# Moving the output head behind the cached values' products in each attention slot

### What is the reference?

```python
kc = k_cache[block_table].reshape(bsz, L, HK, D)
vc = v_cache[block_table].reshape(bsz, L, HK, D)
k_all = jnp.concatenate([kc, k], axis=1)
v_all = jnp.concatenate([vc, v], axis=1)
scores = jnp.einsum('bqhd,bkhd->bhqk', q, k_all) * SCALE
scores = jnp.where(valid[:, None, None, :], scores, -1e+30)
probs = jax.nn.softmax(scores, axis=-1)
o = jnp.einsum('bhqk,bkhd->bqhd', probs, v_all)
return jnp.einsum('bse,de->bsd', o.reshape(bsz, seqlen, HQ * D), Wo)
```

### What does the change do?

The output head's call is moved two statements down, so that it follows the values and precedes the next turns. Nothing else is altered.

```diff
             for n in range(ALL_PAIRS):
                 if n + 2 < ALL_PAIRS:
                     scores(n + 2)
-                if n >= OUT_LAG:
-                    output((n - OUT_LAG) // PAIRS, (n - OUT_LAG) % PAIRS)
                 if n % HKH == 1 and n > HKH:
                     own_values(n // HKH - 1)
                 values(n)
+                if n >= OUT_LAG:
+                    output((n - OUT_LAG) // PAIRS, (n - OUT_LAG) % PAIRS)
                 if n + 1 < ALL_PAIRS:
                     turn_probs(n + 1)
```

### What did one profiled run look like?

The page is one execution under the profiler, slowest core; times in us unless marked ns, Lnnn a source line. Parts: engine busy times, 40 slices in busy tenths (PEclk is TensorE's granted clock), DMA queues, the critical chain, the costliest instruction groups (busy, mean ns, idle before and its releaser), DMA issues.

```text
span 1443.7 us, 29802 instructions
## 1 busy us (share of the span) xinstructions
PE 1420.0 (98%) x8638; PEld 1249.4 (87%) x8638; DVE 1090.2 (76%) x2403; ACT 961.8 (67%) x2260; POOL 569.5 (39%) x567
## 2 busy tenths in 40 slices
PE   9999999998899999999999999999999999999998
PEld 6888888877799999999988999999998888888886
DVE  6898888959999999999999999999983211114743
ACT  5677777759988888888898888888883111113420
POOL 1777777744444444444444444444420000000000
PEclk9999999999999999999999999999999999999999
DMA  7334344588677777777899999877747434230001
GB/s 264 102 110 147 110 139 127 159 288 264 191 204 211 209 213 211 211 209 212 211 305 244 230 229 233 221 211 210 210 141 203 119 95 115 72 101 1 0 1 59
DMA packets 269726, 245.15 MB, mean 170 GB/s; under 512 B 38210, under 2 KB 237138, under 8 KB 266130
## 3 DMA queue, kind: packets, MB, share of 16 engines
q1 hardware_dynamic: 236946, 145.55, 36.0%
q0 software_dynamic: 30912, 88.45, 22.2%
q10 hardware_dynamic: 1728, 9.44, 1.7%
HBM read 210.33 MB, written 27.26 MB: 165 GB/s over the span
## 4 chain that ended last, share of the span: by engine, by line
PE 89%; DVE 6%; ACT 2%; issue 2%; DMA 1%; SPq 0%; ACTq 0%; POOL 0%; DVEq 0%; POOLq 0%
PE o_ps L790 13%; PE pt_ps L770 7%; PE mm L725 5%; PE mm L729 5%; PE mm L726 5%; PE sc L759 4%; PE sc L761 4%; PE sc L760 4%; PE out_ps L810 4%; PE out_ps L812 4%; PE out_ps L811 4%; PE bank L885 3%; PE bank L889 3%; PE bank L881 3%; PE bank L895 3%; PE tn L741 2%
## 5 line engine op out<-in xcount | busy, mean ns | idle before, releaser
L1790 POOL DMA_INDIRECT vc<-in_vcache,vrow x256 | 267.5, 1045 | 379.9 <-PE o_ps L790 320.8
L790 PEld LDWEIGHTS o_ps<-pT,vc 128*128 128x128 f32 x2048 | 267.2, 191 | 22.9 <-ACT pT L1119 2.1
L790 PE MATMUL o_ps<-pT,vc 128*128 128x128 f32 x2048 | 270.5, 275 | 0.5 <-ACT pT L1119 0.5
L1083 ACT ACTIVATE probs<-probs,rows 128x544 f32<-128x544 f32 x256 | 191.9, 750 | 35.7 <-DVE rows L1370 35.7
L1370 DVE CUSTOM_DVE_ANT_0 probs<-sc,mask 128x544 f32<-128x544 f32 x256 | 184.8, 722 | 31.0 <-PE sc L761 29.7
L1119 ACT COPY pT<-pt_ps 128x512 f32<-128x512 f32 x256 | 149.9, 585 | 64.7 <-PE pt_ps L770 64.5
L1399 DVE TENSOR_TENSOR kl<-kc,k_hi 128x544 fp32r<-128x544 f32 x256 | 184.5, 721 | 3.7 <-ACT k_hi L1098 3.7
L759 PE MATMUL sc<-k_hi,q_lo 128*128 128x256 f32 (+1 forms) x512 | 168.1, 328 | 13.3 <-DVE kl L1399 12.8
L1098 ACT CAST k_hi<-kc 128x544 fp32r<-128x544 f32 x256 | 163.0, 637 | 0.0
L725 PE MATMUL mm<-w_hi,xt_lo 128*128 128x512 f32 x384 | 158.2, 412 | 1.6 <-ACT w_hi L1041 1.5
L1769 POOL TENSOR_TENSOR rstd<-var,halfs 128x4 f32<-128x4 f32 x80 | 116.9, 1462 | 93.1 <-DVE var L1329 93.1
(11 more groups left out here) (190 smaller groups left out, 3035.4 us busy)
## 6 DMA issues: line engine op xcount, KB each, us to landing
kc<-in_kcache SPq DMA_DIRECT2D x1024, 64.0 KB
q_d<-stage SPq DMA_DIRECT2D x64, 256.0 KB, 2.4
q<-q_d POOLq DMA_DIRECT2D x64, 256.0 KB
w_raw<-in_wqkv SPq DMA_DIRECT2D x11, 1024.0 KB, 5.8
wo_raw<-in_wo ACTq DMA_DIRECT2D x8, 1024.0 KB, 8.8
w_f<-in_w_gu SPq DMA_DIRECT2D x11, 512.0 KB, 3.8
b_gu<-in_b_gu SPq DMA_DIRECT2D x32, 172.0 KB, 6.0
a_gu_raw<-b_gu SPq DMA_DIRECT2D x10, 512.0 KB, 5.2
```

Source lines behind the costliest of these rows:

```text
L790: last = nc.tensor.matmul(o_ps[:, u % 2, g * P:(g + 1) * P], vc[u % 2][:, c, D * g:D * g + D], pT[:, n % 2, c * P:(c + 1) * P], start=(g = ...
L1083: nc.scalar.activation(probs[:, n % 2, 0:KEYS], probs[:, n % 2, 0:KEYS], ACT.Exp, bias=minv[:, n % 2:n % 2 + 1], scale=-1.0, accum_out=psu ...
L1790: nc.gpsimd.indirect_dma_start(out=vc[u % 2][:, i, :], out_offset=None, in_=t["vcache"], in_offset=bass.IndirectOffsetOnAxis(ap=vrow[:, u, ...
```

### How long did it take before?

| what | before |
|---|---|
| median of 3 runs (lowest, highest) | 1445.98 us (1444.61, 1446.94) |
| the profiled execution, time and span | 1445.59 us, 1443.7 us |
| PE busy | 1420.0 us (98%) |
| DVE busy | 1090.2 us (76%) |
| ACT busy | 961.8 us (67%) |
| granted TensorE clock | 1.0 |
| chain of work that ended last | PE 89%, DVE 6%, ACT 2%, issue 2% |

### What happened to the run time?

Slower: a run takes 1.7% more time than it did.

The kernel went from 1446.46 us (1444.61 to 1448.99, 4 runs) to 1470.73 us (1470.62 to 1471.45, 4 runs): 24.3 us slower, ratio 1.0171 with a 95% interval of 1.0159 to 1.0184. The forecast was 1473 us with a range of 1458 to 1486.

The account below looks back on a forecast made before the run. TensorE was taken to set the pace. Waits for the copy, 0.54 us in each of 59 units, gave 32 us; less perhaps 4 us absorbed and about 1 us gained, net +27 us: 1473 us, range 1458 to 1486.

Parts of the forecast that it names:

- TensorE sets the pace: Attention slots: TensorE never rests long, each slot of about 2.8 us being one unbroken row of products.
- the moved output head, 0.7 us of TensorE's time, had hidden the copy: Slot's output products, before the values until now: their 0.7 us hides ScalarE's 0.59 us copy of the turned probabilities.
- The wait in the single slot: Values' weight load behind the scores: TensorE waits for the copy 0.22, 0.11 and 0.21 us in three slots.
- The estimate of 0.05 us: From copy end to the waiting values' load: about 0.05 us to see the signal, estimated from 0.04 us.
- The fourth slot: Last slot of each unit: the own values' three products stand ahead of the values and hide the copy; no loss.
- The sum: Waits over all slots with an output head: 0.54 us per unit of four slots, 59 units, 32 us.
- waits elsewhere would absorb perhaps 4 us: Ahead of the scores' loads, TensorE idles 16.6 us for VectorE; a slower TensorE would absorb perhaps 4 us.
- output heads would gain about 1 us: Output heads that wait for the low half of their input gain about 1 us by coming later.
- the way to the other side: Values and unit ends 0.7 us earlier free buffers, start later work earlier: about 1441 us; faster given 0.07.

### Why was the prediction right?

The main cause of the 24.3 us is that the cached values' products now wait for ScalarE's copy of the turned probabilities. Idle time of TensorE's weight loads that this copy ends rose from 2.1 to 21.6 us. With the changed order kept and the copy cut to half its columns, which leaves out half of the data, the kernel took 1446.76 us, the time of before (1445.19 us beside it) within 0.2%.

- That TensorE sets the pace, so that a wait in it lengthens the slot: right. From the copy of the 20th pair to that of the 256th it took 735.5 us instead of 710.8, which is 24.7 of the span's 25.1 us.
- That the moved output head, 0.7 us of TensorE's time, had hidden the copy: right. The copy takes 0.59 us, and in the slot traced after the change it ends 0.17 us behind the point at which the scores leave TensorE free for the next weights. Running the values one pair late, so that they need the copy of the slot before, brought the changed order to 1447.35 us; the same edit in the old order gives 1447.06 us.
- The wait in the single slot: right. The forecast was 0.22, 0.11 and 0.21 us in three slots of a unit and none in the fourth. Measured over all slots with an output head, the median distance from the start of the last scores' product to the values' load is 0.22, 0.11 and 0.21 us in the changed kernel; with late values, where nothing waits, it is 0.00 us. The estimate of 0.05 us from the end of the copy to the load that waits for it is the median measured too. The fourth slot, where the own values' products cover the copy, went from 3.46 to 3.48 us.
- The sum was a little high, in the loss of a unit. The three waits of 0.54 us lengthened the three slots by 0.47 us (0.19, 0.08 and 0.20 us on average, in slots that were not already long); the fourth grew by 0.01 us. Times 59 that is 28.2 us and not 32. How the rest of each wait is taken back is not shown.
- That waits elsewhere would absorb perhaps 4 us: about right. The 21 slots that were already longer than their kind in the old order lost nothing (68.8 and 68.6 us in all); at the rates of the others they would have lost 3.4 us. 28.2 less 3.4 and less the 0.2 us that these slots became shorter is 24.6, against the measured 24.7 us. Why each of them was long is not shown for all; in the stretch from 729 to 766 us of the old order, which holds 9 of them, the scores' weight loads idled 1.9 us for VectorE and 0.9 us for nothing that the profile shows.
- That output heads would gain about 1 us: the idle time ahead of their first weight load fell from 3.0 to 1.9 us over all 256 heads. In the lengths of the slots this gain is not to be seen by itself.
- That values and unit ends that come 0.7 us earlier might shorten the time, the way to the other side: this did not happen. With the values one pair late, where nothing waits, the values' load comes 0.60 us earlier behind the scores in the changed order, and the time is 1447.35 against 1447.06 us.
- A cost that the prediction did not name is that TensorE now goes from split products to plain float32 ones and back twice a slot. The output head's first product reads 471 ns instead of 397, which looks like 19 us over 256 of them. It costs nothing: with the values one pair late the two orders differ by 0.3 us, while the long reading stays in the changed one.

### What carries over to other kernels?

When one engine is full and another makes something for it, list what the full engine does between asking and using, and compare that sum with the helper's time plus the signals. Here TensorE had 0.46 us of scores between the end of the turns and the values, against 0.04 us until the copy starts, 0.59 us of copy and 0.05 us until the waiting load starts. Independent work such as an output head belongs in that gap. It may stand on either side of the other filler: with the head behind the turns and ahead of the next scores the kernel took 1445.31 us, the time of before. Moved out of the gap, it costs the uncovered rest in nearly every slot. Where the gap can't be filled, the result can be used one round later, which cost about 2 us here, or the helper's operation made shorter.

### What did the runs show that had not been expected?

- With 24 us more of waiting, TensorE is "busy" 25.7 us more in the profile, at 98% in both: the share of busy time can't show this loss. The distance between starts can.
- Idle time before weight loads has to be read by what ended it. The loads of the turns idled 31.9 us after the change and 0.1 us before, more than the whole loss. But with the values one pair late they idle 32.5 us in the changed order, at 1447.35 us. Only the part that ends with the copy comes with a loss of time.
- A product's duration is no price either. An output head's first product, of 512 columns, reads 0.48 us behind plain float32 products and not 0.40, and the slot stays at 2.78 us with late values. It starts that much earlier: 0.81 us from the values' start to the head's there (933.85 to 934.66), where the old order has 0.89 us from the values' start to the turns' (938.95 to 939.84). With the head behind the turns, at the time of before, it reads 470 ns too.
- A copy of 256 columns takes 373 ns and one of 512 columns 587 ns (medians), so half the columns save 0.21 us, little more than a third.
